# Forming the lower weight parts of units 17 to 20 on VectorE instead of GpSimd

**Profile.** How to read it: one execution, slowest core, us unless ns; L and a number is a source line. 1 busy time by engine, 2 the same in 40 slices (tenths; PEclk the granted TensorE clock), 3 DMA queues, 4 the chain that set the end, 5 groups by cost and what they waited for, 6 DMA issues and landing times.

```text
span 1608.1 us, 22334 instructions
## 1 busy us (share of the span) xinstructions
PE 1516.9 (94%) x6780; PEld 1177.8 (73%) x6780; DVE 1047.0 (65%) x1757; ACT 541.8 (34%) x841; POOL 842.0 (52%) x740
## 2 busy tenths in 40 slices
PE   6999999999999899999999999989979999997859
PEld 5877777777777678778788787867757777766634
DVE  6467806984981356565255565539868888489996
ACT  3311132111111334333233343325434545444522
POOL 3222213222321677777377777248766766188840
PEclk9999999999999899999999999989989999999979
DMA  6343432222224655556355555576685777655555
GB/s 213 111 156 116 147 127 90 66 78 77 72 70 103 173 170 176 171 163 185 116 165 168 164 175 162 183 208 208 210 206 155 234 205 204 208 192 194 177 205 220
DMA packets 110081, 258.27 MB, mean 161 GB/s; under 512 B 19005, under 2 KB 20660, under 8 KB 109978
## 3 DMA queue, kind: packets, MB, share of 16 engines
q0 software_dynamic: 39536, 111.78, 26.1%
q1 hardware_dynamic: 69290, 141.03, 25.2%
q10 hardware_dynamic: 1152, 4.19, 0.6%
HBM read 187.47 MB, written 72.03 MB: 161 GB/s over the span
## 4 chain that ended last, share of the span: by engine, by line
PE 76%; DVE 7%; DMA 5%; POOL 5%; ACT 3%; issue 2%; DVEq 1%; SPq 0%; POOLq 0%; ACTq 0%
PE yb L514 21%; PE yb L516 20%; PE yb L515 20%; PE ab L495 3%; DVE msg_lo L993 3%; PE ab L496 2%; DMA y_dram<-evict 2%; DMA gath<-y_dram,idx_all 2%; PE perm_b L505 2%; POOL agg L1289 1%; POOL agg L1287 1%; PE yb L626 1%; PE cnt_b L495 1%; PE perm_b L495 1%; POOL agg L1284 1%
## 5 line engine op out<-in xcount | busy, mean ns | idle before, releaser
L514 PE MATMUL yb<-w_hi,xt_hi 128*128 128x512 f32 (+1 forms) x1680 | 671.7, 400 | 12.5 <-DVE xt_lo L330 9.2
L516 PE MATMUL yb<-w_hi,xt_lo 128*128 128x512 f32 (+1 forms) x1680 | 665.1, 396 | 0.0
L515 PE MATMUL yb<-w_lo,xt_hi 128*128 128x512 f32 (+1 forms) x1680 | 664.1, 395 | 0.0
L514 PEld LDWEIGHTS yb<-w_hi,xt_hi 128*128 128x128 f32 (+1 forms) x1680 | 314.4, 187 | 92.7 <-DVE xt_lo L330 11.7
L516 PEld LDWEIGHTS yb<-w_hi,xt_lo 128*128 128x128 f32 (+1 forms) x1680 | 313.9, 187 | 78.1
L515 PEld LDWEIGHTS yb<-w_lo,xt_hi 128*128 128x128 f32 (+1 forms) x1680 | 314.4, 187 | 75.2
L658 ACT ACTIVATE evict<-yb 128x512 f32<-128x512 f32 (+1 forms) x190 | 113.0, 595 | 691.4 <-PE yb L516 673.8
L1198 POOL DMA_INDIRECT gath<-y_dram,idx_all x264 | 269.9, 1023 | 124.3 <-issue 58.5
L1162 POOL TENSOR_TENSOR w_lo<-w_stage,w_hi 128x512 fp32r<-128x512 f32 x96 | 147.4, 1536 | 335.7 <-ACT w_hi L642 320.1
L1195 POOL DMA_INDIRECT w_slot<-inv_dram,idx_all x176 | 175.9, 999 | 101.8 <-DVE idx_all L996 40.6
L993 DVE SCALAR_TENSOR_TENSOR msg_lo<-gath,w_slot,msg_hi 128x512 fp32r<-128x512 f32 x132 | 99.1, 751 | 143.1 <-ACT msg_hi L710 142.8
(11 more groups left out here) (232 smaller groups left out, 1628.4 us busy)
## 6 DMA issues: line engine op xcount, KB each, us to landing
w_stage<-in_weights SPq DMA_DIRECT2D x174, 256.0 KB, 3.3
y_dram<-evict SPq DMA_DIRECT2D x144, 256.0 KB
agg<-in_ffn_weight POOLq DMA_DIRECT2D x16, 512.0 KB, 4.5
rz_dram<-evict SPq DMA_DIRECT2D x27, 256.0 KB
agg<-in_bias POOLq DMA_DIRECT2D x2, 2560.0 KB, 21.2
agg<-in_x SPq DMA_DIRECT2D x9, 512.0 KB, 4.2
agg<-rz_dram SPq DMA_DIRECT2D x9, 512.0 KB, 3.5
gath<-y_dram,idx_all POOLq DMA_INDIRECT x264, 3.8
```

The lines of the kernel that those rows point to most:

```text
L514: pe.matmul(o, xh, w_hi[:, s, k, :], start=k == 0, stop=False)
L515: pe.matmul(o, xh, w_lo[:, s, k, :], start=False, stop=False)
L516: return pe.matmul(o, xl, w_hi[:, s, k, :], start=False, stop=k == KT - 1)
```

**Starting point.**

- median of 3 runs: 1610.79 us (1609.26 to 1611.55)
- the profiled execution's own time: 1611.57 us
- its span: 1608.1 us
- mean granted TensorE clock: 0.98 of full speed
- TensorE matmul busy: 1516.9 us, 94%
- VectorE busy: 1047.0 us, 65%
- ScalarE busy: 541.8 us, 34%
- GpSimd busy: 842.0 us, 52%
- chain that ended last: TensorE / VectorE / transfers / GpSimd: 76% / 7% / 5% / 5%

**Reference program.**

```python
out = x @ root + bias
for r in range(8):                       # 8 relations
    mask = (edge_type == r)
    sums = segment_sum(x[src] * mask[:, None], dst, num_segments=1250)
    cnt = segment_sum(mask, dst, num_segments=1250)
    out = out + (sums / maximum(cnt, 1.0)[:, None]) @ weight[r]
z = concatenate([out, x], axis=1) @ w_gate + b_gate
h = tanh(out) * z + x * (1.0 - z)
...                                      # x is layer-normed before, added after; then
x = x + einsum('bsi,oi->bso', fake_quant(layernorm(x)), ternary(weight_ffn))
```

**Change tried.** In units 16 to 19 GpSimd no longer forms `w_lo` of the next unit; VectorE does, 8 times a unit, each one behind the pairs of its tile. VectorE's program for these units, which before was loops over four pairs in units 16, 18 and 19, is now written out tile by tile.

```diff
--- before.py
+++ after.py
@@ -1048,17 +1048,24 @@
                 split(0, 0, 1)
                 split(1, 1, 1)
                 dve.wait_ge(agg_set, 32)
-                at = sum(pairs_c1[:NT])
-                edges(0, at, 1)
-                for m in range(NT):
-                    edges(at, at + pairs_c1[NT + m], 1)
-                    at += pairs_c1[NT + m]
-                    dve.wait_ge(y_ready, ROOT_R * NT + m + 1)
-                    dve.wait_ge(agg_added, PAIRS + at + MB)
-                    n = nr(m)
-                    dve.tensor_tensor(agg[0:n, m, :], yb[m % 2][0:n, :], agg[0:n, m, :], ALU.add).then_inc(root_added, 1)
-                    dve.wait_ge(root_added, m + 1)
-                edges(at, PAIRS, 1)
+                at = 0
+                for u in range(ROOT_R - 1, ROOT_R + 3):
+                    for m in range(NT):
+                        count = (pairs_c1 + pairs_c2)[(u - ROOT_R + 1) * NT + m]
+                        edges(at, at + count, 1)
+                        at += count
+                        if u == ROOT_R:
+                            dve.wait_ge(y_ready, ROOT_R * NT + m + 1)
+                            dve.wait_ge(agg_added, PAIRS + at + MB)
+                            n = nr(m)
+                            dve.tensor_tensor(agg[0:n, m, :], yb[m % 2][0:n, :], agg[0:n, m, :], ALU.add).then_inc(root_added, 1)
+                            dve.wait_ge(root_added, m + 1)
+                        if 1 <= m <= KT:
+                            g, s = u * KT + (KT + m), u % 2
+                            dve.wait_ge(w_hi_done, g)
+                            dve.wait_ge(w_lo_done, g - 1)
+                            dve.tensor_tensor(w_lo[:, (s + 1) % 2, m - 1, :], w_stage[:, (m - 1) % STG, :],
+                                              f(w_hi[:, (s + 1) % 2, m - 1, :]), ALU.subtract).then_inc(w_lo_done, 1)
 
 
             done(dve.tensor_tensor(nmean[0:TP, :], mv[0:TP, :, 0], mv[0:TP, :, 1], ALU.mult))
@@ -1218,7 +1225,7 @@
                             if half == 0:
                                 pool.wait_ge(w_kept, 2 * (q + 1))
                             gather_pair(q + AHEAD, half)
-                        if 1 <= m <= KT and n != 3:
+                        if 1 <= m <= KT and n < 3:
                             pool.wait_ge(w_lo_done, u * KT + (KT + m - 1))
                             w_split_lo(u * KT + (KT + m), (s + 1) % 2, m - 1)
                         if (n, s, m) == (4, 1, 2):
```

**Effect.** The edit saved 1.0% of the run time.

| | before | after |
|---|---|---|
| median | 1610.03 us | 1593.31 us (1592.94 to 1594.66) |
| profiled execution / its span | 1611.57 / 1608.1 us | 1593.58 / 1590.2 us |
| VectorE busy | 1047.0 us | 1027.1 us |
| GpSimd busy | 842.0 us | 797.6 us |

The ratio is 0.9898, interval [0.9881, 0.9915]: 16.7 us less. (Both medians are of four executions; the 1610.79 us of the page before were of three.) The profiled execution of the kernel before was its slowest of four, so that the two spans differ by 17.9 us.

What follows compares the result with a forecast made beforehand. In units 16 to 19 TensorE was taken to wait for VectorE's msg_lo, held up by GpSimd's w_lo, losing about 21 us. Of these 13 were expected back: 1610.8 - 13 = 1598 us, range 1589 to 1607.

Steps and rivals of the forecast that it cites:

- TensorE loses about 21 us there to late msg_lo: Units 16 to 19: 52 matmuls missing per 160 us, 12 us lost, scaled to some 290 undisturbed us: about 21 us.
- GpSimd's subtractions hold VectorE up by 1.2 us each, 38 us in all: Units 16 to 19: each GpSimd w_lo delays VectorE about 1.2 us; removing all 32 frees 38 us of VectorE's time.
- the whole 19 us that msg_lo lost in its window: Later stretch: 94 msg_lo at 0.918 and 1.050 us, not 0.751, lose 19 us beside 16 w_lo of GpSimd.
- VectorE comes out about 16 us better off: Units 16 to 19: 38 us of VectorE's time removed, 32 subtractions of 0.687 us, 22 us, added; about 16 us better.
- The 22 us of new work on VectorE hurt little, because they stand behind a tile's last add: VectorE's 32 new subtractions follow a tile's last add while ScalarE forms the next msg_hi; w_hi is ready, no waiting.
- the slower forecast: Units 16 to 19: 2.3 us records mostly unfelt waiting, half the 22 us reaches TensorE; near 1621 us, chance slower 0.06.
- 13 of the 21 us come back: Units 16 to 19: of TensorE's 21 us loss, 13 expected back, a share by judgement.
- ScalarE's two copies per tile: Units 16 to 19: ScalarE's two extra copies per tile still delay one msg_hi, a reason for expecting only 13 us.
- The waits at the start of unit 16 and for the gather in unit 17 stay: Waits at unit 16's start and for the gather near 1180 us come from transfers and stay; no size given.

**Why the prediction was right, and where its sizes were off.**

The main cause: while GpSimd ran a subtraction of two tiles in SBUF, a VectorE instruction beside it stood still. In units 16 to 19 of the kernel before, 23 of GpSimd's 31 recorded subtractions held one up: 17 times a msg_lo, which took 2.08 to 2.40 us in place of 0.75, and 6 times a one-hot tile, which took 1.71 to 1.97 us in place of 0.29. With w_lo on VectorE there is nothing left of that, and by the rows of waits TensorE's weight loads wait for msg_lo 13 times between 1100 and 1340 us in place of 38. Putting 28 GpSimd subtractions with unused results into the changed kernel took the stage of units 16 to 19 from 298.9 back to 316.9 us (316.6 before the change), and msg_lo from 0.75 to 0.88 us on average. As many GpSimd instructions in the same places that only write, most of them 1.4 us long, cost 2.1 us. So it is the reading beside VectorE that costs, not that GpSimd is busy or issues its gathers later.

The steps of the forecast, 1598 us with 1589 to 1607 as range, against 1593.3 measured:

- **TensorE loses about 21 us there to late msg_lo.** Supported in kind: 643 matmuls in 160 us before, 695 after, the same as in units 12 to 15, so that all of the 12 us lost in that window came back. The scaling of these 12 us to the whole stage gave 9 us more, and the stage shortened by 17.7 us in all, which leaves 5.7 for the rest of it; the scaling was somewhat too high.
- **GpSimd's subtractions hold VectorE up by 1.2 us each, 38 us in all.** Right in kind and in size, though not all on msg_lo: the 23 held-up instructions lost 34 us, 25 on msg_lo and 9 on one-hot tiles, 1.1 us for each of the 31 subtractions. The other eight subtractions fell mostly beside adds to agg and held up one smaller instruction by about 1 us, others by less. The forecast took the whole 19 us that msg_lo lost in its window, and nothing of the one-hot tiles.
- **VectorE comes out about 16 us better off.** Right: its busy time fell by 20 us in the whole kernel, from 1047.0 to 1027.1.
- **The 22 us of new work on VectorE hurt little, because they stand behind a tile's last add.** Supported: a second subtraction of 0.687 us at the same places cost 43% of itself, 8.2 of 19.2 us. By that share the 22 us cost about 9.5 us (an estimate), so the subtractions are not free, only cheaper than the hold-ups. The mechanism of the slower forecast (half of the new work reaches TensorE) is thus real in size. It was outweighed, since what was removed stood mostly on msg_lo itself. That the new subtraction waits for nothing holds for the 28 between 1070 and 1360 us, with 0.3 us of idle time ahead of them; a later one, at 1367.5 us, waited 5.5 us for its w_hi, whose weights had landed late.
- **Left out of the sum: VectorE's program without loops.** Written out, with w_lo still on GpSimd, the kernel took 1604.7 us against 1608.0, ratio 0.9981 [0.9971, 0.9991], and the stage 3.5 us less. The forecast gave this part no time. This is the term that was missed; the stage's other 14 us (a difference of single executions) are the move itself.
- **13 of the 21 us come back.** The whole change brought 16.7 us. From the ratio of 0.9981 to that of 0.9898 the move alone brought about 13 us, uncertain by some 3. That the forecast share meets it is in part luck: it was a judgement on a loss scaled too high, and no run tried what it was based on, ScalarE's two copies per tile. From 1220 to 1380 us they left next to nothing to lose (695 matmuls, and TensorE idle for 1.3 us).
- **The waits at the start of unit 16 and for the gather in unit 17 stay.** Right for the gather: the longest wait of TensorE for msg_lo went from 7.9 to 7.2 us. The tile of unit 16 at which the stage begins was copied at 1079.6 and 1079.4 us.

**What to carry to other kernels.**

Cost a subtraction or add on GpSimd not by its own 1.3 us alone but by what VectorE loses beside it: here 1.1 us each on average and about 1.5 us where it held an instruction up, most often the one that TensorE waited for. VectorE did the same work in 0.69 us, and its load fell from 141 to 127 us of 160 for having one job more. A GpSimd that only wrote was the cheaper neighbour, 2.1 us for 28 instructions. VectorE's side work stood behind a tile's last add, while ScalarE formed the next msg_hi, and there more of it cost less than half of itself; no run tried it at another place.

**What the runs showed of the hardware.**

**Which of VectorE's instructions GpSimd holds up.** In the timeline of the kernel before, the msg_lo of 2.30 us in the earlier trace rows, recorded from 1302.20 to 1304.50 us, has this row of GpSimd beside it:

```profile
1302.63 1.31 POOL L1162 TENSOR_TENSOR w_lo<-w_stage,w_hi 128x512 fp32r<-128x512 f32 x1
```

Of its 2.30 us, 0.75 are its own and about 1.5 hold-up; it ended 0.56 us behind GpSimd's. The adds to agg, whose second input lies in PSUM, kept 0.68 to 0.69 us beside every GpSimd subtraction. The Trainium skill, "SBUF — State Buffer", section "Who interferes with whom", says that a VectorE instruction with two SBUF inputs contends with a GpSimd instruction that reads SBUF and not with one that only writes. The runs agree: msg_lo took 0.88 us on average with the extra reading instructions of GpSimd and 0.77 with the writing ones, against 0.75 with neither; seven msg_lo into which a write began 0.2 to 0.5 us after their start kept 0.75 us.

The one-hot tiles, a tensor_scalar with one SBUF input, grew beside the writing instruction too: 0.290 to 0.372 us. The same section names tensor_scalar among those that can take the shared ports, when their operands meet its conditions; this agrees.

They also grew beside gathers. In the kernel before, 24 of the stage's 168 one-hot tiles took 0.49 to 0.53 us right behind an add, each with a GpSimd gather's record ending beside it, as

```profile
1300.22 0.94 POOL L1198 DMA_INDIRECT gath<-y_dram,idx_all  x1 [0.30 <-DVE msg_lo L993]
1300.70 0.51 DVE L991 TENSOR_SCALAR onehot<-iota,low_s 128x128 fp32r<-128x128 f32 x1
```

That is some 5 us of VectorE's records. With VectorE's program written out and w_lo still on GpSimd only one such tile was left, with the whole change none. Whether this is where the 3 us of the written-out program come from, no run shows.

The section also says that whoever issues first blocks the other. By the records, msg_lo began 0.43 us ahead of GpSimd's subtraction and was the one to be stretched, while the subtraction kept its 1.31 us; so it was in all 23 cases of the stage, with leads of 0.2 to 0.6 us. Here the measurement decides; whether a record's start is the moment at which the ports are taken, no run shows.

**A stage with two speeds.** Behind unit 19 VectorE and GpSimd both work on tiles in SBUF nearly without a pause (131 and 122 of the 140 us from 1405 to 1545 us of the kernel before). The kernel with GpSimd's 28 extra subtractions, which has the same program from there on, ran the gate's matmuls in 130.9 us (1406.5 to 1537.4), the kernel before in 140.2 (1405.6 to 1545.8). Groups of 1405 to 1545 us, VectorE, before:

```profile
L1084 DVE TENSOR_TENSOR agg<-agg 128x512 f32<-128x512 f32 x18 | 36.4, 2023 | 0.6
...
L1096 DVE SCALAR_TENSOR_TENSOR w_stage<-agg,sm,extra 128x1024 f32<-128x1024 f32 x9 | 11.5, 1273 | 0.0
...
L1091 DVE TENSOR_TENSOR sm<-sm 128x1 f32<-128x1 f32 x9 | 11.0, 1218 | 0.3
```

and with the extra subtractions (lines numbered ten higher):

```profile
L1094 DVE TENSOR_TENSOR agg<-agg 128x512 f32<-128x512 f32 x18 | 25.2, 1402 | 0.6
L1106 DVE SCALAR_TENSOR_TENSOR w_stage<-agg,sm,extra 128x1024 f32<-128x1024 f32 x9 | 21.4, 2383 | 0.0
...
L1101 DVE TENSOR_TENSOR sm<-sm 128x1 f32<-128x1 f32 x9 | 1.4, 160 | 0.3
```

The hold-ups fell on other instructions: the add of 2.02 us took 1.40, the scaling of 1.27 us took 2.38. Over a tile's two adds, one scaling and the 128x1 add (1.22 us before, 0.16 here) that is 6.5 against 5.3 us. So the same program took 9 us less in this one execution. The rows fit two orders in which the engines meet; that the order is the cause, and what set it, was not tried and stays open.
